# Two float16 parts in place of three bf16 parts for the fp8 projection weights

**Profile.** The page is one execution under the profiler, slowest core; times in us unless marked ns, Lnnn a source line. Parts: engine busy times, 40 slices in busy tenths (PEclk is TensorE's granted clock), DMA queues, the critical chain, the costliest instruction groups (busy, mean ns, idle before and its releaser), DMA issues.

```text
span 2341.4 us, 42682 instructions
## 1 busy us (share of the span) xinstructions
PE 1991.2 (85%) x13428; PEld 1227.2 (52%) x13525; DVE 1810.2 (77%) x4024; ACT 1404.0 (60%) x3555; POOL 1170.3 (50%) x1397
## 2 busy tenths in 40 slices
PE   5999888998689999999999996695786657888677
PEld 3444365665367777677677774463343223333245
DVE  4899686675689998999998877664985996888564
ACT  1777621452378888888888883232466563777643
POOL 3444102442688888888888763334771122333100
PEclk7899979999899999999999997797798675999999
DMA  5576511775300000000100004423994113777200
GB/s 143 144 177 179 150 46 60 239 255 172 70 24 19 20 23 17 17 21 19 21 22 17 3 1 165 135 87 109 250 255 134 41 32 81 181 186 182 74 15 27
DMA packets 258182, 223.21 MB, mean 95 GB/s; under 512 B 36585, under 2 KB 237900, under 8 KB 257708
## 3 DMA queue, kind: packets, MB, share of 16 engines
q1 hardware_dynamic: 234668, 178.72, 27.6%
q0 software_dynamic: 12240, 32.39, 5.3%
q10 hardware_dynamic: 11056, 9.38, 1.3%
HBM read 141.98 MB, written 79.32 MB: 95 GB/s over the span
## 4 chain that ended last, share of the span: by engine, by line
PE 56%; DVE 17%; POOL 7%; issue 7%; ACT 4%; DMA 4%; SPq 3%; POOLq 0%; ACTq 0%; DVEq 0%
PE bank L3277 8%; PE bank L743 4%; PE bank L711 4%; PE bank L3237 4%; PE bank L3226 3%; PE bank L1589 3%; PE bank L3270 3%; PE bank L1602 3%; PE bank L2174 3%; PE bank L3213 3%; PE bank L3205 2%; PE bank L3258 2%; DMA cut<-a_parts 2%; POOL f_hr L3597 2%; POOL f_rows L3579 1%
## 5 line engine op out<-in xcount | busy, mean ns | idle before, releaser
L3277 PE MATMUL bank<-f_w,f_zc 128*128 128x512 bf16 x1074 | 267.0, 383 | 27.0 <-DVE f_zc L3385 18.5
L3597 POOL TENSOR_TENSOR f_hr<-f_hr,half_pow 128x4 f32<-128x4 f32 x192 | 245.1, 1276 | 84.4 <-DVE f_hr L3394 84.2
L964 ACT ACTIVATE a_PT<-bank 128x512 f32<-128x512 f32 x384 | 214.6, 603 | 80.0 <-PE bank L718 75.1
L850 DVE TENSOR_REDUCE a_nm<-bank 128x2 f32<-128x512 f32 x384 | 242.7, 682 | 24.5 <-PE bank L711 22.4
L711 PE MATMUL bank<-a_stack_k,a_stack_q 57*128 57x256 bf16 (+1 forms) x768 | 163.5, 297 | 86.0 <-DVE a_nm L850 44.7
L3489 ACT ACTIVATE f_Pm<-bank,f_nmax 128x128 f32<-128x128 f32 x512 | 183.0, 384 | 73.4 <-DVE f_nmax L3409 73.2
L3277 PEld LDWEIGHTS bank<-f_w,f_zc 128*128 128x128 bf16 x1152 | 112.3, 99 | 122.4 <-issue 25.1
L850 DVE TENSOR_REDUCE f_w<-bank 128x2 f32<-128x512 f32 x256 | 162.3, 679 | 9.9 <-PE bank L711 8.4
L964 ACT ACTIVATE f_w<-bank 128x512 f32<-128x512 f32 x256 | 141.3, 600 | 46.9 <-PE bank L718 36.3
L3404 DVE TENSOR_TENSOR f_raw<-bank,f_hr 128x512 f32<-128x512 f32 x192 | 131.4, 684 | 42.9 <-POOL f_hr L3597 42.8
L3586 POOL TENSOR_TENSOR f_cf<-f_cbr,f_cmr 128x516 f32<-128x516 bf16 x128 | 157.1, 1227 | 12.6 <-DVE f_cb L3434 11.0
(11 more groups left out here) (410 smaller groups left out, 5195.7 us busy)
## 6 DMA issues: line engine op xcount, KB each, us to landing
o<-a_sums SPq DMA_DIRECT2D x32, 512.0 KB
cut<-a_parts SPq DMA_DIRECT2D x64, 192.0 KB
cut<-a_parts SPq DMA_DIRECT2D x96, 128.0 KB
m_w<-in_w SPq DMA_DIRECT2D x32, 368.0 KB
moe_out<-m_oe ACTq DMA_DIRECT2D x32, 256.0 KB
cut<-f_w SPq DMA_DIRECT2D x32, 192.0 KB, 3.5
cut<-f_w SPq DMA_DIRECT2D x48, 128.0 KB, 2.7
f_w<-cut SPq DMA_DIRECT2D x32, 192.0 KB, 3.6
```

Of the source, the lines that this page charges most:

```text
L850: v.tensor_reduce(self.nm[:, g % 2, :, at % self.J, at // self.J], self.k.bank[h % 3][:, :].rearrange("p (n m) -> p n m", n=2), AX.X, ALU. ...
L964: a.activation(self.PT[:, h % 8, :, :].rearrange("p m n -> p (m n)"), self.k.bank[3 + h % 3][:, :], ACT.Exp).then_inc(self.a_exp.sem, 1)
L3277: x = t.matmul(ps[:, :], self.zc[:, b % 2, j, c_, :], self.fp8.w3[:, m, c_, at:at + BANK], start=(m == 0 and c_ == 0), stop=(m == 2 and c_ ...
L3597: g.tensor_tensor(f, f, self.k.half_pow[:, 0:self.HPB], ALU.pow).then_inc(self.g_hr.sem, 1)
```

**Old kernel.**

| | before |
|---|---|
| median of 3 runs | 2351.12 us (2346.47 to 2360.08) |
| span of the profiled execution | 2341.4 us |
| TensorE busy, whole span | 1991.2 us (85%) |
| VectorE busy, whole span | 1810.2 us (77%) |
| ScalarE busy, whole span | 1404.0 us (60%) |
| GpSimd busy, whole span | 1170.3 us (50%) |
| the projection matmuls (line 3277) | 606.8 to 1393.3 us of the span |

**Computes.**

```python
def _fp8_linear_pertensor(x, wq, w_scale, in_scale):
    xq = _div_clamp_fp8(x, in_scale)
    return jnp.einsum('bsi,oi->bso', xq * in_scale, wq) * w_scale

def _ln(x, w, b):
    mu = jnp.mean(x, axis=-1, keepdims=True)
    var = jnp.mean(jnp.square(x - mu), axis=-1, keepdims=True)
    return (x - mu) * jax.lax.rsqrt(var + EPS) * w + b
```

**Modification.** The weights are divided by the largest input scale times weight scale of their projection, multiplied by 32, and cut into two float16 parts. What was taken out is put back where it costs no work per unit: the epsilon column is multiplied by the square of the factor (one column for each of q, qx, k and kx, so the squares get four times as many buffers), and the smoothing factor of the first 16 heads takes the factor of v. For the largest scale a row of 1024 input scales is loaded to every partition, and about a dozen small VectorE operations stand ahead of the expert loop. The cutting of a piece loses one ScalarE and one VectorE pass. The weights take 48 KB of a partition in place of 72 KB; 20 KB of spare space are held for the stage before.

```diff
-        self.w3 = s("w3", [P, 3, DC, self.NW], BF16)
+        self.cut_w = s("cut_w", [P, 2, DC, self.NW], F16)
+        self.in_rows, self.most, self.least_sq = s("in_rows", [P, 4, D]), s("most", [P, 4]), s("least_sq", [P, 4])
...
     def parameters(self, v):
...
+            c.mark(v.tensor_scalar(self.in_rows[:, j, :], self.in_rows[:, j, :], ws[:, j:j + 1], None, ALU.mult))
+            c.mark(v.tensor_scalar(self.wins[:, j, :], self.ins[:, j, :], ws[:, j:j + 1], W_TOP, ALU.mult, ALU.mult))
+        c.after()
+        c.mark(v.tensor_reduce(most[:, :], self.in_rows[:, :, :], AX.X, ALU.max, apply_absolute_value=True))
...
+        c.mark(v.tensor_scalar(self.rsmooth[:, 0:HEADS1], self.rsmooth[:, 0:HEADS1], most[:, 3:4], 1.0 / W_TOP, ALU.mult, ALU.mult))
...
+        c.mark(v.reciprocal(most[:, :], most[:, :]))
+        c.after()
+        c.mark(v.tensor_tensor(self.least_sq[:, :], most[:, :], most[:, :], ALU.mult))
...
     def first(self, a, n):
         a.wait_ge(self.v_centred.sem, self.v_centred.at(n + 1))
-        a.copy(self.part(n, 0), self.rest[:, n % 3, :]).then_inc(self.a_w0.sem, 1)
-
-    def left(self, v, n):
-        x = self.rest[:, n % 3, :]
+        a.copy(self.part(n, 0), self.rest[:, n % 2, :]).then_inc(self.a_w0.sem, 1)
+
+    def second(self, v, n):
         v.wait_ge(self.a_w0.sem, self.a_w0.at(n + 1))
-        v.tensor_tensor(x, x, self.part(n, 0), ALU.subtract).then_inc(self.v_rest.sem, 1)
-
-    def second(self, a, n):
-        a.wait_ge(self.v_rest.sem, self.v_rest.at(n + 1))
-        a.copy(self.part(n, 1), self.rest[:, n % 3, :]).then_inc(self.a_w1.sem, 1)
-
-    def third(self, v, n):
-        v.wait_ge(self.a_w1.sem, self.a_w1.at(n + 1))
-        v.tensor_tensor(self.part(n, 2), self.rest[:, n % 3, :], self.part(n, 1), ALU.subtract).then_inc(self.v_w2.sem, 1)
+        v.tensor_tensor(self.part(n, 1), self.rest[:, n % 2, :], self.part(n, 0), ALU.subtract).then_inc(self.v_w1.sem, 1)
...
-            for m in range(3):
+            for m in range(2):
                 for c_ in range(DC):
-                    x = t.matmul(ps[:, :], self.zc[:, b % 2, j, c_, :], self.fp8.w3[:, m, c_, at:at + BANK],
-                                 start=(m == 0 and c_ == 0), stop=(m == 2 and c_ == DC - 1))
+                    x = t.matmul(ps[:, :], self.zc[:, b % 2, j, c_, :], self.fp8.cut_w[:, m, c_, at:at + BANK],
+                                 start=(m == 0 and c_ == 0), stop=(m == 1 and c_ == DC - 1))
...
     def dve(self, v):
-        v.memset(self.sq[:, :, :, HD1:HD1 + 1], HD1 * EPS).then_inc(self.v_eps.sem, 1)
+        c.mark(v.memset(self.sq[:, :, :, :, HD1:HD1 + 1], 1.0))
+        c.after()
+        for j in range(4):
+            x = self.sq[:, j, :, :, HD1:HD1 + 1]
+            x = v.tensor_scalar(x, x, self.fp8.least_sq[:, j:j + 1], None, ALU.mult)
```

More of the change, by code:

```diff
@@ L9 @@
 BF16 = mybir.dt.bfloat16
+F16 = mybir.dt.float16
 U16 = mybir.dt.uint16
@@ L32 @@
 FP8_MAX = 448.0
+W_TOP = 32.0
 I2 = 1024
@@ L1167, in allocate_staging @@
         s = lambda name, n: self.k.sb(f"f_{name}", [P, n, self.STG], F32, ctx)
-        self.stage, self.rest = s("stage", 2), s("rest", 3)
+        self.stage, self.rest = s("stage", 2), s("rest", 2)
         self.mean = self.k.sb("f_mean", [P, 2, self.STG // HD1], F32, ctx)
@@ L1172, in signals @@
         claim, n = self.k.sig.claim, len(self.cuts)
-        self.d_par, self.v_par = claim("f_d_par", 6, 16), claim("f_v_par", 1)
+        self.d_par, self.v_par = claim("f_d_par", 7, 16), claim("f_v_par", 1)
         self.d_kv = claim("f_d_kv", 1, 16)
         self.d_st = [claim(f"f_d_st{i}", n // 2, 16) for i in range(2)]
-        self.a_scaled, self.v_centred, self.a_w0, self.v_rest, self.a_w1, self.v_w2 = (
-            claim(f"f_{x}", n) for x in ("a_scaled", "v_centred", "a_w0", "v_rest", "a_w1", "v_w2"))
+        self.a_scaled, self.v_centred, self.a_w0, self.v_w1 = (
+            claim(f"f_{x}", n) for x in ("a_scaled", "v_centred", "a_w0", "v_w1"))
     def load_parameters(self, sp):
@@ L1182, in load_parameters @@
                          (self.ins[:, :, :], A["in_scales"]), (self.hln[:, :], A["head_ln"]),
-                         (self.ws[:, :], A["w_scales"].partition_broadcast(P)), (self.smooth[:, :], A["smooth"])):
+                         (self.ws[:, :], A["w_scales"].partition_broadcast(P)), (self.smooth[:, :], A["smooth"]),
+                         (self.in_rows[:, :, :].rearrange("p j i -> p (j i)"), A["in_rows"].partition_broadcast(P))):
             sp.dma_start(dst, src).then_inc(self.d_par.sem, 16)
@@ L1205, in parameters @@
     def parameters(self, v):
-        c, ws, ws2 = self.k.dve, self.ws, self.ws2
-        v.wait_ge(self.d_par.sem, self.d_par.at(6))
+        c, ws, ws2, most = self.k.dve, self.ws, self.ws2, self.most
+        v.wait_ge(self.d_par.sem, self.d_par.at(7))
         c.mark(v.reciprocal(self.rins[:, :, :], self.ins[:, :, :]))
@@ L1210, in parameters @@
         for j in range(4):
-            c.mark(v.tensor_scalar(self.wins[:, j, :], self.ins[:, j, :], ws[:, j:j + 1], None, ALU.mult))
+            c.mark(v.tensor_scalar(self.in_rows[:, j, :], self.in_rows[:, j, :], ws[:, j:j + 1], None, ALU.mult))
[3 more added lines that the diff above has]
+        c.after()
+        c.mark(v.tensor_scalar(most[:, :], most[:, :], FLT_MIN, None, ALU.max))
+        c.after()
+        c.mark(v.tensor_scalar(self.rsmooth[:, 0:HEADS1], self.rsmooth[:, 0:HEADS1], most[:, 3:4], 1.0 / W_TOP, ALU.mult, ALU.mult))
+        c.after()
+        c.mark(v.reciprocal(most[:, :], most[:, :]))
+        c.after()
+        c.mark(v.tensor_tensor(self.least_sq[:, :], most[:, :], most[:, :], ALU.mult))
+        for j in range(4):
+            c.mark(v.tensor_scalar(self.wins[:, j, :], self.wins[:, j, :], most[:, j:j + 1], None, ALU.mult))
+        c.after()
+        c.mark(v.tensor_scalar(self.least_sq[:, 0:3], self.least_sq[:, 0:3], HD1 * EPS * W_TOP * W_TOP, None, ALU.mult))
+        c.mark(v.memset(self.least_sq[:, 3:4], HD1 * EPS))
         for at in (0, 4):
@@ L1219, in part @@
         _, _, col = self.cuts[n]
-        return self.w3[:, m, self.cuts[n][1], col:col + self.STG]
+        return self.cut_w[:, m, self.cuts[n][1], col:col + self.STG]
     def scaled(self, a, n):
@@ L1232, in centred @@
         x, mean = self.stage[:, i, :].rearrange("p (h d) -> p h d", h=heads), self.mean[:, i, :]
-        rest = self.rest[:, n % 3, :].rearrange("p (h d) -> p h d", h=heads)
+        rest = self.rest[:, i, :].rearrange("p (h d) -> p h d", h=heads)
         v.wait_ge(self.a_scaled.sem, self.a_scaled.at(n + 1))
-        if n >= 3:
-            v.wait_ge(self.v_w2.sem, self.v_w2.at(n - 2))
+        if n >= 2:
+            v.wait_ge(self.v_w1.sem, self.v_w1.at(n - 1))
         if self.PARTS[self.cuts[n][0]][0] == "v":
@@ L1313, in allocate @@
             self.cut, self.cutf = s("cut", [P, 2, NG, TOP_K], U32), s("cutf", [P, 2, NG, TOP_K])
-            space = Space(self.fp8.w3[:, :, :, :].rearrange("p m c n -> p (m c n)").bitcast(F32))
+            space = Space(self.fp8.cut_w[:, :, :, :].rearrange("p m c n -> p (m c n)").bitcast(F32))
             self.in_tile, self.at_place = space.take([P, NG, TOP_K, 2, TILES], BF16), space.take([P, NG, TOP_K, P], BF16)
@@ L1657, in dve @@
             if not odd and 0 <= n - 2 < len(self.fp8.cuts):
-                self.fp8.left(v, n - 2)
-            if odd and 0 <= n - 3 < len(self.fp8.cuts):
-                self.fp8.third(v, n - 3)
+                self.fp8.second(v, n - 2)
             if odd and 0 <= n < len(self.fp8.cuts):
@@ L1853, in act @@
             n, odd = divmod(e - 2, 2)
-            if odd and 0 <= n - 2 < len(self.fp8.cuts):
-                self.fp8.second(a, n - 2)
             if not odd and 0 <= n - 1 < len(self.fp8.cuts):
@@ L3066 @@
     KIND = {"q": 0, "qx": 1, "k": 2, "v": 3}
+    SQUARES = {"q": 0, "qx": 1, "k": 2, "kx": 3}
     GATHERED, ADDED, MOMENTS, SECOND, SHIFTED, TURNED, SCALED, CLIPPED, ROUNDED = -23, -20, -14, -13, -12, -11, -10, -9, -8
@@ L3129, in allocate @@
         self.zc, self.zm, self.cT = s("zc", [P, 2, 4, DC, P], BF16), s("zm", [P, 4, DC, P], BF16), s("cT", [P, 2, DC, P])
-        self.sq, self.raw = s("sq", [P, self.NSQ, HPB, HD1 + 1]), s("raw", [P, self.NRAW, BANK])
+        self.sq, self.raw = s("sq", [P, 4, self.NSQ, HPB, HD1 + 1]), s("raw", [P, self.NRAW, BANK])
         self.hr = s("hr", [P, self.NHR, HPB])
@@ L3274, in project @@
             t.wait_ge(self.v_z.sem, self.v_z.at(b + 1))
-            for m in range(3):
+            for m in range(2):
                 for c_ in range(DC):
-                    x = t.matmul(ps[:, :], self.zc[:, b % 2, j, c_, :], self.fp8.w3[:, m, c_, at:at + BANK],
-                                 start=(m == 0 and c_ == 0), stop=(m == 2 and c_ == DC - 1))
+                    x = t.matmul(ps[:, :], self.zc[:, b % 2, j, c_, :], self.fp8.cut_w[:, m, c_, at:at + BANK],
+                                 start=(m == 0 and c_ == 0), stop=(m == 1 and c_ == DC - 1))
```

(22 more changed lines are left out.)

**Predicted.** The prediction took TensorE to bound the fp8 attention, with VectorE and its handshake with GpSimd as the new limit. From 2351 us, 48 us less there and 2 us more for scale operations gave about 2305 us, 8 times in 10 between 2284 and 2328.

**Effect.** About level: a run takes 0.38% less time than it did.

| | before | after |
|---|---|---|
| median of the runs | 2350.96 us | 2342.68 us |
| ratio to before, 95% interval | 1 | 0.9962 (0.9943 to 0.998) |
| span of the profiled execution | 2341.4 us | 2332.4 us |
| projection matmuls, first to last start | 606.8 to 1393.3 us | 606.6 to 1381.9 us |

A forecast was written before the change was run, and what follows sets the result against it.

The forecast's parts named there:

- TensorE sets the pace: fp8 attention, 900 to 1000 us: TensorE, busy 98.13 of 100 us, was taken to limit the 50.0 us batch.
- Two of six matmuls are 0.43 us a block, 5.2 us a batch: Projected blocks of fp8 attention: TensorE work removed, 0.43 us times 12 blocks, 5.2 us a batch, 83 us in 16 batches.
- At most 4.6 us of a batch come back, as VectorE needs 45.4 us; likely 3 us: fp8 attention: VectorE's work caps the gain at 74 us in all; expected batch about 47 us, about 48 us less in all.
- The wait for the squares gets shorter with the matmuls ahead of them: fp8 attention: VectorE's wait for ScalarE's squares, 36.1 us in all, was to shrink; no size given.
- The wait for GpSimd stays: fp8 attention: VectorE's 42.8 us in all of waiting for GpSimd's powers was to remain, GpSimd being nearly as full.
- The expert stage gains nothing from the passes that fall away: Expert stage, 500 to 560 us: dropped passes worth nothing, TensorE always busy, VectorE and ScalarE idle 40% or more.
- the 1 to 3 us for the operations on the scales: Ahead of the expert loop: small operations on the scales may cost 1 to 3 us.
- The clock as the way to a slower kernel: fp8 attention: gaps on TensorE lower the granted clock to 0.83, 46 us more, 2397 us; slower by over 0.5% given 0.02.

**Why the prediction was wrong.**

The main cause: VectorE, in its fixed order and with its hand-over to GpSimd, already held the regular batches of the fp8 attention at 49.9 us, and the third part of the weights on TensorE added only 0.14 us to that. Cutting TensorE from 49.1 to 45.2 us of work per batch moved the batch from 50.05 to 49.91 us, and cutting it to 40 us, with a single pass, left it at 49.90 us.

- **"TensorE sets the pace", from 98% busy and a chain of waits full of matmuls.** This is the step that failed: removing TensorE work was taken to shorten the batch by more than half of that work. The busy share was right, and so was the chain, but both engines had nearly the same length: TensorE 49.1 us, VectorE's loop 49.9 us. With two loops so close, the chain follows the one that released last, mostly TensorE, and says nothing of how little stands behind it. With each of the two parts multiplied twice, four passes in place of the three, the batch grew to 54.84 us, so the kernel before lay right at the bend.
- **Two of six matmuls are 0.43 us a block, 5.2 us a batch.** Right as work: a block takes 0.86 us where it took 1.29 us, at full granted clock in both. TensorE's busy time fell by only 3.9 us of a batch. The ends of matmuls are modelled in the records, so it is no exact measure of work: the same matmuls show as 45.3 us a batch in the changed kernel and as 44.7 us when VectorE no longer waits for GpSimd's powers.
- **At most 4.6 us of a batch come back, as VectorE needs 45.4 us; likely 3 us.** The mis-sized term: 0.14 us came back. VectorE's idle 4.6 us were no slack. Between 700 and 1250 us before, VectorE was busy for 499.3 of 550 us; of the 50.7 us of idle time 25.6 us were waits for GpSimd's powers and 14.3 us for ScalarE's squares, and the remaining 10.8 us are gaps of a few tens of ns between instructions. The two waits did not change, and work and gaps together stayed at 46.4 us a batch.
- **"The wait for the squares gets shorter with the matmuls ahead of them."** In the regular batches it did not: over eleven of them it went from 14.3 to 14.2 us. The long one of these waits, 0.98 us, stands behind a block of the cross keys, four fp32 matmuls in 1.73 us, which the change does not touch; TensorE came to it no earlier, but stood idle for 1.38 us until a copy by ScalarE was done. Over the whole stage the wait fell from 36.1 to 31.0 us, so all but 0.1 us of that lay outside these eleven batches.
- **The wait for GpSimd stays.** Right: 25.6 us in both. That it held the batch was shown by taking it out, with VectorE scaling by ones in place of the powers. Without it the kernel before fell from 50.05 to 49.27 us a batch, where TensorE stopped it, and the changed kernel to 48.64 us and 2324.7 us. So the change was worth 0.64 us a batch there, and 0.14 us with the wait in place. The wait explains 1.27 us of the changed kernel's batch, not all its 2.3 us, since some VectorE instructions that began during one of GpSimd's got longer.
- **The expert stage gains nothing from the passes that fall away.** Not contradicted: the last step of the first rounding began at 605.47 us before and 605.25 us after. But in four variants of the changed kernel, whose work ahead of the attention is the same, it began between 604.2 and 617.1 us, so a gain of a few us, or the 1 to 3 us for the operations on the scales, could not have been seen in one pair of executions.
- **The clock as the way to a slower kernel.** It did not happen: from 700 to 1380 us the granted clock was 1.00, the upper level, with TensorE 90% busy in the regular batches as with 98%.

Where the small gain came from can be added up from the profiled executions. From the first rounded input to the last projection matmul the stage took 788.0 us before and 776.9 us after, 11.1 us less; the spans differ by 9.0 us, so some 2 us were lost elsewhere. The first two batches, with the pipeline filling, gave 2.1 us, the twelve regular ones 1.7 us, the next 2.1 us. The last batch gave 5.2 us, which is the full 12 times 0.43 us: there VectorE has no next batch to prepare, TensorE was busy for 98 to 99% of the time in both kernels, and each matmul that went was time. So the kernel got faster, as forecast, mostly by the start and the end of the stage (9.4 of the 11.1 us), which the forecast did not set apart: that the direction came out is in good part luck. The last batch of the kernel before, in its chain of waits:

```profile
1371.70 1.72 PE bank L3270 x4
1373.41 0.87 PE bank L3258 x8
1374.29 0.89 PE bank L3226 x8
1375.23 1.24 PE bank L3277 x5
```

and after:

```profile
1368.60 1.72 PE bank L3280 x4
1370.31 0.89 PE bank L3236 x8
1371.20 0.86 PE bank L3287 x4
```

Both are matmuls end to end, whereas in the middle of the stage the changed kernel's chain ran through GpSimd and VectorE.

The reading that would have helped is of VectorE, not of TensorE. The Trainium skill's page "Perfetto Trace Analysis", section "Identifying the Most-Contended Engine", says that the busy share of matmuls is a poor measure for TensorE, and has its headroom judged by its share of peak arithmetic and by the share of weight loads instead, while for VectorE the busy share is a fair one. This case's trace agrees for the kernel before: weight loads were 70.3% and VectorE 90.8% of the window, which names VectorE. It does not agree with four passes of matmuls: there weight loads were 68.5% and VectorE 86.8%, which names VectorE again, but TensorE, with matmuls busy for 99.3%, set the batch. So the share names a candidate, and the runs decide.

**What to carry to other kernels.**

Before a cut on one engine is given a price, add up for each other engine its work, the waits that the cut does not touch, and its small gaps: where that sum comes near the period, as here 45.4 + 2.3 + 1.3 + about 1 us of 50.05, the cut pays only down to there. With all its waits any engine's sum fills the period, so each wait needs its reason: which instruction ends it, and whether that one will come earlier after the cut. An engine that is 98% busy and fills the chain of waits can still lie less than a per cent from the next limit (here 50.05 against 49.91 us), and the chain doesn't tell; a stretch where the other engine is lighter, such as the last batch, shows what the cut is worth without it. A test that adds work tells as much as one that takes it away: next to the three passes of the kernel before, one more cost nearly 5 us a batch and one less gave 0.14 us.

**What the runs showed of the hardware that was not expected.**

A VectorE pass over 128x516 bf16 values took a steady 423 ns when it read a flat row and wrote three strided ones. With strided rows on both sides the same operation took 339 ns at best but 971 ns in the middle and up to 2332 ns; 71 of 83 such passes took over 0.5 us, and every one of these ended 0.19 to 0.21 us after a GpSimd instruction that ran beside it. The Trainium skill's page "SBUF — State Buffer", section "Who interferes with whom", says that VectorE in its two-port modes and GpSimd exclude each other for whole instructions, whoever comes second being blocked. The 2.33 us pass agrees: it began 0.03 us after one GpSimd instruction, and ended 0.2 us after the next. That the layout is what put the pass into such a mode was not tested by itself. Another VectorE operation, which subtracts one 128x516 tensor from another, showed a like delay in the changed kernel: 12 of 89 took 1.29 us in place of 0.68 to 0.69 us, and these 12 alone began while GpSimd's multiplication of 128x512 values ran.
